# Low-rank products over 32 rows in two row groups, adapter keys moved ahead of the first expansion, first stream normed and shifted first

**Profile.** How to read it: one execution, slowest core, us unless ns; L and a number is a source line. 1 busy time by engine, 2 the same in 40 slices (tenths; PEclk the granted TensorE clock), 3 DMA queues, 4 the chain that set the end, 5 groups by cost and what they waited for, 6 DMA issues and landing times.

```text
span 204.4 us, 3558 instructions; the slowest of 8 cores (201.6 to 204.4 us)
## 1 busy us (share of the span) xinstructions
PE 177.2 (87%) x1260; PEld 140.7 (69%) x1260; DVE 117.6 (58%) x300; ACT 99.8 (49%) x288; POOL 31.3 (15%) x44
## 2 busy tenths in 40 slices
PE   8387878988599999999977999889988899899883
PEld 3285655656499979998965879768547545677852
DVE  6253876765600157938995557669875279842031
ACT  1254686851667065372161562537871249706610
POOL 7215000008000000346573000000000200000000
PEclk9889999999999999999999999999799999999998
DMA  4945549999980067000000000000000000000000
GB/s 85 231 152 115 120 100 253 302 303 332 355 302 13 0 180 234 0 3 2 0 0 0 5 0 0 0 3 0 0 3 0 0 5 0 2 3 0 0 0 26
DMA packets 5520, 15.98 MB, mean 78 GB/s; under 512 B 976, under 2 KB 3296, under 8 KB 4736
## 3 DMA queue, kind: packets, MB, share of 16 engines
q1 hardware_dynamic: 5504, 15.77, 26.3%
HBM read 15.04 MB, written 0.72 MB: 77 GB/s over the span
## 4 chain that ended last, share of the span: by engine, by line
PE 58%; DVE 20%; issue 6%; DMA 6%; ACT 5%; SPq 2%; POOL 1%; DVEq 0%; POOLq 0%; ACTq 0%
PE bank L723 25%; PE bank L890 7%; PE bank L870 3%; PE bank L844 3%; PE bank L730 3%; DVE AREA L1406 3%; DMA W<-wts 3%; DVE AREA L1418 3%; PE bank L691 2%; PE bank L942 2%; PE bank L988 2%; DVE AREA L1409 2%; DMA KST<-split_dram 2%; DVE SP L1508 2%; ACT AREA L1155 2%
## 5 line engine op out<-in xcount | busy, mean ns | idle before, releaser
L723 PE MATMUL bank<-AREA,W 128*128 128x128 f32 x288 | 35.0, 278 | 1.2 <-ACT AREA L1166 0.7
L723 PEld LDWEIGHTS bank<-AREA,W 128*128 128x128 f32 x288 | 33.2, 192 | 2.7 <-DVE AREA L1433 1.0
L870 PE MATMUL bank<-CON,AREA 128*128 128x128 f32 x128 | 20.5, 284 | 2.2 <-ACT AREA L1155 2.0
L890 PE MATMUL bank<-AREA,VP 128*32 128x128 f32 (+1 forms) x192 | 17.9, 322 | 3.8 <-DVE AREA L1418 2.5
L870 PEld LDWEIGHTS bank<-CON,AREA 128*128 128x128 f32 x128 | 14.3, 143 | 9.2 <-issue 8.8
L723 PE MATMUL bank<-Y,W 128*128 128x128 f32 (+1 forms) x120 | 17.0, 294 | 2.9 <-DVE Y L1373 2.0
L1155 ACT ACTIVATE AREA<-AREA,NM 128x256 f32<-128x256 f32 x32 | 15.9, 501 | 7.1 <-DVE NM L1409 7.0
L723 PEld LDWEIGHTS bank<-Y,W 128*128 128x128 f32 x120 | 14.9, 191 | 6.2 <-DVE Y L1373 2.8
L1155 ACT ACTIVATE AREA<-bank,NM 128x256 f32<-128x256 f32 x32 | 14.8, 475 | 4.5 <-DVE NM L1397 4.5
L1120 ACT ACTIVATE Y<-AREA 128x256 f32<-128x256 f32 x12 | 5.0, 416 | 24.5 <-DVE AREA L1355 24.5
L890 PEld LDWEIGHTS bank<-AREA,VP 128*32 128x32 f32 x192 | 10.6, 113 | 8.3 <-issue 5.1
(11 more groups left out here) (181 smaller groups left out, 311.1 us busy)
## 6 DMA issues: line engine op xcount, KB each, us to landing
W<-wts SPq DMA_DIRECT2D x2, 2048.0 KB, 11.4
W<-wts SPq DMA_DIRECT2D x2, 768.0 KB, 15.6
W<-wts SPq DMA_DIRECT2D x1, 1536.0 KB, 28.3
W<-wts SPq DMA_DIRECT2D x1, 1280.0 KB, 21.4
W<-wts SPq DMA_DIRECT2D x1, 1152.0 KB, 18.1
W<-wts SPq DMA_DIRECT2D x1, 1024.0 KB, 25.2
W<-wts SPq DMA_DIRECT2D x3, 256.0 KB, 6.0
SP<-con SPq DMA_DIRECT2D x1, 512.0 KB, 16.5
```

The source lines that it names most:

```text
L723: last = pe.matmul(ps[:, mt * n:(mt + 1) * n], wt(name, kt, m0 + mt * P, m0 + (mt + 1) * P), rhs(kt), start=(kt == 0), stop=(kt == kts - 1))
L870: last = pe.transpose(ps[:, kt * S + i * R:kt * S + (i + 1) * R], PR[:, (BEFORE[k] + v) % HEADS, i, kt * P:(kt + 1) * P], ident)
L890: last = pe.matmul(long_bank[p0:p0 + 2 * HD, t * S:t * S + columns(k)], value_buffer[k][:, kt, h // 2, h % 2].rearrange("p a d -> p (a d)" ...
```

**Starting point.**

- time, 3 runs: median 206.72 us (206.67 to 207.33)
- profiled execution: 206.5 us; span of its slowest core 204.4 us
- busy share of the span: PE 87%, PE weight loads 69%, DVE 58%, ACT 49%, POOL 15%
- cores: spans 201.6 to 204.4 us, granted TensorE clock 0.981 to 1.000
- 53.0 to 56.2 us, ahead of the first expansion: PE busy 1.39 of 3.20 us, granted clock 1.00
- 74.0 to 80.0 us, norm, shift and tanh projection of L1: PE busy 6.00 of 6.00 us, clock 1.00
- 79.9 to 92.0 us, low-rank products and mixes: PE busy in all of it, clock 1.00
- 118.0 to 130.0 us, second norm and feed-forward of L1: PE busy 11.53 of 12.00 us, clock 1.00
- chain that ended last: PE 58%, DVE 20%, issue 6%, DMA 6%, ACT 5%

**Computes.**

```python
# L0, its end: E = 256, INNER = 1024
y = layer_norm(hidden, ln2_w, ln2_b)
y = gelu(y @ fc_w + fc_b)            # the first expansion
x = hidden + y @ proj_w + proj_b
# L1
xa = _ln(x, ln1_w, ln1_b)
sx = concatenate([state[:, 1:2] - xa[:, :1], xa[:, :-1] - xa[:, 1:]], axis=1)
xxx = tanh((xa + sx * maa_x) @ maa_w1).reshape(b, l, 5, 32)
xxx = einsum('blfd,fde->blfe', xxx, maa_w2)      # five low-rank products of depth 32
xm = xa[:, :, None] + sx[:, :, None] * (maa_stack + xxx)
xk, xw, xv, xr, xg = (xm[:, :, j] for j in range(5))
w = exp(-exp(time_decay + tanh(xw @ td_w1) @ td_w2))
r, k, v, g = xr @ Wr.T, xk @ Wk.T, xv @ Wv.T, silu(xg @ Wg.T)
...                                              # scan over time, group norm, gate, Wo
xc = _ln(x1, ln2_w, ln2_b)
sx2 = concatenate([state[:, 0:1] - xc[:, :1], xc[:, :-1] - xc[:, 1:]], axis=1)
xk2, xr2 = xc + sx2 * ffn_maa_k, xc + sx2 * ffn_maa_r
x = x1 + sigmoid(xr2 @ Wfr.T) * (square(relu(xk2 @ Wfk.T)) @ Wfv.T)
# L3
k = einsum('bsh,oh->bso', context, w_k)          # the adapter keys
```

**Modification.** Five edits. The weights of the adapter keys (`k3`) get a chunk of their own ahead of those of L1. Their product runs as filler of the norm ahead of the first expansion, and ScalarE's copy of it is a stage of its own (`k3_copy`), inside the first expansion. In `lowrank`, the weights and the tanh rows are cut to the 32 rows of the mix, both banks are opened first, and the products of the two mixes alternate. In the norms 2 and 3 VectorE's last step (`normed`) is taken out of `norm` and done, per stream, right ahead of that stream's shift. The feed-forward's products follow both shifts as before.

```diff
--- before.py
+++ after.py
@@ -73,10 +73,11 @@
     [("v0", D, D)],
     [("kv2", D, 2 * D), ("o0", D, D)],
     [("fc0", D, INNER), ("pr0", INNER, D)],
+    [("k3", D, D)],
     [("maa1", D, 2 * P), ("maa2", NMIX * P, D), ("td1", D, P), ("td2", P, D)],
     [("rk", D, D), ("rv", D, D), ("rr", D, D), ("rg", D, D), ("ro", D, D)],
     [("fk", D, D), ("fr", D, D), ("fv", D, D)],
-    [("k3", D, D), ("v3", D, D), ("q3", D, D), ("o3", D, D)],
+    [("v3", D, D), ("q3", D, D), ("o3", D, D)],
     [("qkv1", D, 3 * D), ("o1", D, D), ("q2", D, D), ("o2", D, D)],
     [("fc1", D, INNER), ("pr1", INNER, D)],
 ]
@@ -199,11 +200,15 @@
             out = [("warm", 3)] + each(("center", n), of=of) + [("warm", 3)] + each(("rstd", n), of=of) + (list(filler) or [("warm", 5)])
         else:
             out = each(("center", n), ("rstd", n), of=of) + list(filler)
-        return out + [("table", table)] * bool(table) + each(("normed", n), of=of) * (n not in FOLDED)
+        return out + [("table", table)] * bool(table) + each(("normed", n), of=of) * (n not in FOLDED and n not in (2, 3))
 
     def split(which, k):
 
         return [(name, k, tile) for tile in range(DT) for name in (which, which + "_split")]
+
+    def shifted(n, name):
+
+        return [stage for s in both for stage in (("normed", s, n), (name, s))]
 
     def attend(k, of=both, between={}):
 
@@ -221,9 +226,9 @@
     out = [("table", LOG_EXP), ("warm", 7)] + each(("center", 0)) + [("k", 0, 0), ("k_split", 0, 0), ("key_mask",)] + each(("rstd", 0))
     out += [("k", 0, 1), ("k_split", 0, 1), ("fold_bias", 0), ("bias_put", 0)] + split("q", 0) + [("v", 0), ("masks",), ("q_stack", 0, 0), ("v_put", 0)]
     out += attend(0, between={0: [("q_stack", 0, 1)], 1: [("q_stack", 0, 2)], 3: [("q_stack", 0, 3)]})
-    out += norm(1, table=GELU, filler=[("k", 2, 0)])
-    out += mlp(0, meanwhile=[("k", 2, 1)])
-    out += norm(2, table=EXP_TANH, filler=[("v", 2)]) + each(("shift",)) + [("v_put", 2), ("k3",)] + each(("lora",)) + [("mean_weights",)]
+    out += norm(1, table=GELU, filler=[("k", 2, 0), ("k3",)])
+    out += mlp(0, meanwhile=[("k", 2, 1), ("k3_copy",)])
+    out += norm(2, table=EXP_TANH, filler=[("v", 2)]) + shifted(2, "shift") + [("v_put", 2)] + each(("lora",)) + [("mean_weights",)]
     decay, keys, values, receptance, gate = range(NMIX)
     out += each(("lowrank", decay)) + [("lowrank", 0, values)] + each(("mix", decay), ("mixed", decay)) + [("lowrank", 1, values)]
     out += each(("mix", keys), ("mix", values), ("mixed", keys), ("decay",), ("mix", receptance), ("mixed", values), ("lowrank", gate), ("mixed", receptance), ("mix", gate)) + [("ruk",)]
@@ -232,7 +237,7 @@
     for m in range(STEPS + SCAN_LAG):
         out += [("scan", m)] + during.get(m, [])
     out += each(("wkv",)) + each(("hcenter",)) + [("warm", 2)] + each(("hrstd",)) + [("fold_k3",)] + each(("rwkv_out",))
-    out += norm(3, table=SIGMOID, filler=[("warm", 3), ("fold_bias", 4), ("warm", 2)]) + each(("shift2",), ("ffn",)) + [("bias_put", 4)] + [("table", LOG_EXP)] + each(("ffn_out",))
+    out += norm(3, table=SIGMOID, filler=[("warm", 3), ("fold_bias", 4), ("warm", 2)]) + shifted(3, "shift2") + each(("ffn",)) + [("bias_put", 4)] + [("table", LOG_EXP)] + each(("ffn_out",))
     out += norm(4, filler=[("v3",)]) + [("pick", 0), ("k", 1, 0), ("q", 1, 0), ("burst", 1, 0, 4)]
     out += attend(1, own, {0: [("k", 1, 1), ("q", 1, 1), ("v", 1)], 2: [("fold_bias", 5), ("v_put", 1)], 3: [("burst", 1, 4, 2), ("bias_put", 5)], 5: [("burst", 1, 6, 2)], 7: [("pick", 1)]})
     out += [("residual_bias",)] + norm(5, own) + [("q", 2, 0), ("burst", 2, 0, 4)]
@@ -935,13 +940,15 @@
             def lowrank(s, i):
                 if i == 0:
                     pe.wait_ge(*emptied(("lora", s)))
-                for j in together(i):
-                    f = MIX_ORDER[j]
-                    ps = open_bank(("mix", s, j))
-                    for mt in range(DT):
-                        last = pe.matmul(ps[:, mt * R:(mt + 1) * R], wt("maa2", f, mt * P, (mt + 1) * P),
-                                         TH[s][:, f * DM // P, :], start=True, stop=True)
-                    close_bank(("mix", s, j), last)
+                banks = {j: open_bank(("mix", s, j)) for j in together(i)}
+                for mt in range(DT):
+                    for j, ps in banks.items():
+
+                        f = MIX_ORDER[j]
+                        rows = slice(f * DM % P, f * DM % P + DM)
+                        last = pe.matmul(ps[:, mt * R:(mt + 1) * R], wt("maa2", f, mt * P, (mt + 1) * P)[rows], TH[s][rows, f * DM // P, :], start=True, stop=True)
+                        if mt == DT - 1:
+                            close_bank(("mix", s, j), last)
 
             def mixed(s, i):
                 f, xm = MIX_ORDER[i], XM[i][s]
@@ -1255,7 +1262,7 @@
                 act.activation(PT3, rows_of(take(key)), ACT.Copy).then_inc(drain_sem(key), 1)
 
             stages = dict(table=table, mean_weights=mean_weights, k=keys, center=center, rstd=rstd, q=queries, k_stack=stack_keys, q_stack=stack_queries, gate=gate, att=att, inverse_turn=inverse, fc=fc, lora=lora, mixed=mixed,
-                          decay=decay, bonus=bonus, hcenter=hcenter, hrstd=hrstd, ffn=ffn, k3=adapter_keys, v3=adapter_values, fold_k3=fold_keys,
+                          decay=decay, bonus=bonus, hcenter=hcenter, hrstd=hrstd, ffn=ffn, k3_copy=adapter_keys, v3=adapter_values, fold_k3=fold_keys,
                           fold_v3=fold_values, adapt_scores=adapt_scores, adapt_turn=adapt_turn)
 
             for kind, *a in order:
```

**Forecast.** With TensorE at full clock, the order of work and product durations were taken to set the time; terms of -0.1, -0.3 and +0.1 gave -0.3 us, carried whole to the end: 206.45 us, range 205.8 to 207.05.

**Outcome.** Slower: a run takes 1.1% more time than it did.

| | kernel before | changed kernel |
|---|---|---|
| median of 20 runs | 206.35 us | 208.41 us |
| ratio | 1 | 1.0110, 95% interval 1.0084 to 1.0135 |
| profiled execution | 206.5 us | 206.85 us |
| span of its slowest core | 204.4 us | 204.7 us |

206.45 us had been predicted, 205.8 to 207.05. The one profiled execution was the fastest of the changed kernel, so the loss has to be read from parts of it and from the spans of all cores in the other runs.

What follows compares the result with a forecast made beforehand.

Steps and rivals of the forecast that it cites:

- only order and durations count: In the three changed stretches TensorE never runs below its full granted clock, so only work order and product durations matter.
- The low-rank products: Calls of eight passes: 0.5 to 0.65 us instead of 0.89, saving 0.25 to 0.4 in each of four paired calls.
- The first three calls: Low-rank calls ahead of the second decay product, which waits for GpSimd's sum: only some 0.1 us saved.
- The fourth call: Low-rank call behind the second decay product, TensorE gapless from there to the scan: 0.25 to 0.4 us saved in full.
- Norming and shifting the first stream first: VectorE hands over the first stream about 0.5 us earlier, the second perhaps 0.1 us later: +0.1 us.
- Ahead of the feed-forward: Bias fold and warm-up products hold TensorE until about 124.2 us anyway, so the new stream order counts 0.
- Moving the adapter keys: Their 1.89 us fill a 1.81 us pause ahead of the first expansion, counted 0; leaving the old place frees little.
- The strongest way to the other side: Row groups do not overlap, decay bank closes after seven passes, VectorE starts 0.33 us later: 207.15 us; slower had chance 0.08.
- the likeliest case: Whole kernel within 0.3% of the time before, chance 0.62; predicted time 206.45 us.

**Why the prediction was wrong.**

The change took the kernel from 206.35 to 208.41 us. Two things add up: about 0.84 us of order, which every core pays, and about 1.4 us of a clock that falls on some core.

**The main cause: pauses of TensorE after which its clock falls.** Forecast was that only order and durations count, because the trace before had the full clock all through the stretch. The step that failed is that it would stay so with work taken out. Before, TensorE was busy in all 10.0 us around tanh projection, low-rank and decay products; changed, in 7.22 of 10.0, with pauses of 1.22, 0.54, 0.49 and 0.53 us. No pause is long. Yet behind them some cores are granted 1.2 instead of 2.4 GHz for a while: on one core 40 passes took 6.36 us, at full clock they take 4.73. The metric is the slowest of eight cores, so one core's spell is enough. Core spans over 205 us were 2.5% of all before and 32% changed, and the median slowest span went from 203.95 to 206.2 us: +2.25, of which 0.84 us is order, so that about 1.4 us is left for the clock. Cores that kept the full clock (0.995 or more on the mean) took 201.65 us before and 202.51 us changed, the order alone.

The decisive run: with idle warm-up products put into the four pauses and nothing else touched, the stretch at full clock took the same 36.29 us, but the median slowest span fell by 1.9 us to 204.3, the kernel took 206.42 us, a ratio of 1.0012 to the kernel before (0.9973 to 1.0051) instead of 1.0110 (1.0084 to 1.0135), and long spans were 5%. Cores at full clock still took 202.54 us: nothing of the order was won back, only clock. The granted clock on a core that had been busy 7.22 of the 10 us before 84 us was 0.57 on the mean from 84 to 88 us, and 1.00 where the pauses were filled to 9.44 busy. The Trainium skill, TensorE: Matmul & The Clock Gate, section "What's actually happening", says that a gate ahead of the array passes a share of the clock's pulses that depends on how busy the array has lately been; these traces agree in kind.

What is not shown: which core falls, and when, differs from run to run, and the same 7.22 us leave other cores at 1.00. Where in the kernel a clock fell is seen in the profiled executions alone, and there some slow cores fell in other stretches (one of the changed kernel's two slowest, at 140 to 150 us). That the loss in the timed executions comes from the four pauses rests on the run that filled them.

**The low-rank products did speed up, but the price of changing the height was put at nothing, without a reason.** Height is the number of rows that a product uses of the array, 128 or 32. Forecast was 0.5 to 0.65 us for a call of eight passes and 0.4 us won in all. The first three calls took 24 passes in 1.38 us, against 2.84: two row groups do overlap, better than forecast, and where a call has one mix and no pair nothing was gained. But alone, the new products made the way from the first expansion to the scan 0.51 us longer at full clock (35.96 against 35.45 us). Piece by piece:

- The first three calls win nothing, where 0.1 us was forecast. TensorE only waits earlier, for VectorE and GpSimd. The second decay product even starts 0.09 us later, because VectorE gets the decay bank later: with the new products alone it is 4.97 us from the start of its norming to its first mix, against 4.78.
- The fourth call takes 0.64 us where 0.89 was: 0.25 us won, the low end of the forecast. But the decay product ahead of it takes 0.64 us up to the next row, where some 0.45 was needed.
- Behind it, the 40 passes up to the next call take 4.67 us instead of 4.47 (83.52 to 88.19 against 83.03 to 87.50), the last two calls, one mix each, 1.08 instead of 0.89, the 16 passes up to the scan 1.81 instead of 1.71: 0.49 us.

That is about 0.2 us for a change from 128 to 32 rows or back. There the weight loads no longer run ahead of the products: the 40 passes' loads start with them (both at 83.52 us), where before they started 0.11 us ahead (84.30 against 84.41 us on core 1). The Trainium skill, TensorEngine Tiling (Array Packing), section "Key Properties", states that changing the tiling mode drains TensorE; the 0.2 us agree. The last two calls have a single mix each, so they pay two changes and pair nothing.

**Norming and shifting the first stream first** was put at +0.1 us and cost 0.33 (35.78 against 35.45 us with the old low-rank products). VectorE's chain up to the second stream's rows, which TensorE was just waiting for, grew from 3.09 to 3.40 us, here on core 0, its first and last row, before and then changed:

```profile
75.30 1.11 DVE L1373 TENSOR_SCALAR XA<-Y,VEC 128x128 f32<-128x128 f32 x4
77.77 0.62 DVE L1462 SCALAR_TENSOR_TENSOR AREA<-AREA,VEC,XA 128x128 f32<-128x128 f32 x2
```

```profile
74.77 0.60 DVE L1380 TENSOR_SCALAR XA<-Y,VEC 128x128 f32<-128x128 f32 x2
77.56 0.61 DVE L1469 SCALAR_TENSOR_TENSOR AREA<-AREA,VEC,XA 128x128 f32<-128x128 f32 x2
```

Before, the first shift started 0.08 us ahead of the recorded end of the norming; changed, it starts 0.03 us behind it for the first stream and 0.11 us for the second. That the shift now waits for the operation just ahead of it is the likely reason; no run takes it apart. The first stream's earlier rows only moved a wait. Ahead of the feed-forward the same order was worth nothing, as forecast: from the scan to the end core 5 took 111.7 us before and 111.5 us changed.

**Moving the adapter keys** was worth nothing in order, as forecast: with them put back, the stretch took the same 36.29 us. But the 1.22 us pause that they left is one of the four. With them back the kernel took 207.98 us, a ratio of 1.0072 to the kernel before (1.0032 to 1.0112), and long spans were 16% instead of 32%; that points to a part in the clock loss, but the intervals of the two ratios overlap, so its size is open. Against a large part speaks the kernel with the keys moved and the old low-rank products: it has this pause and the next, and two of its eight profiled cores had a spell behind them, yet it took 206.28 us, a ratio of 1.0018 (0.9988 to 1.0048), with 2% of long spans.

The strongest way to the other side had been row groups that do not overlap; they did, so neither the likeliest case nor the rival named what happened. That case had the alternating products close the decay bank after seven passes instead of four, three passes late. By the order in the code (decay, keys, decay, at two passes each) it is six, two passes late, so its 0.33 us should have been 0.22.

**What to carry to other kernels.**

When work is taken out of a stretch in which TensorE never rests, ask what it will do in the freed time: if other engines set the pace there, the saving becomes pauses, and two of half a microsecond were enough here for the granted clock to fall behind them on two of eight cores, at 3.2 us each. Look then at the granted clock of every core, not only at the order. Put idle or useful products into such pauses in the same edit. Use 32-row products in runs, paired, with few changes of height between (from products over 128 rows of the array to 32 rows or back): here the two changes around a paired call of four products ate the 0.25 us that it saved.

**What the runs showed that was not expected.**

- Short pauses suffice. The longest was 1.22 us. With only the two of about 0.5 us around the decay products left, two of eight cores lost 3.2 us (39.46 against 36.29 us).
- A fall costs what stands in its way. On core 0 of the changed kernel the granted clock was 0.83 in the first 20 us and 0.982 on the mean, and it still took the same 36.29 us from the first expansion to the scan and ended at 202.9 us, below the 204.7 us of core 2, whose mean was 0.989 but whose fall lay in the mixes. The mean clock of a core alone says little.
- Cores at full clock tell order from clock. Their mean span in the timed executions grew by 0.86 us with the change, as did the stretch in the profile (0.84), while the median slowest span grew by 2.25 us.
- Three calls in a row of eight passes each, over 32 rows in two row groups, took 1.38 us together, 0.46 us a call; a lone call with a change of height at each end took 0.64 us.
